# The row of the token shift by a load of its own, and the token mix by halves, in an eight-core network kernel

### Which function is being tuned?

```python
xn = _ln(x, ln1_w, ln1_b)
sx = _token_shift(xn, state[:, 1])        # state is ctx: row 1 of each sequence comes before token 0
xxx = jnp.tanh((xn + sx * maa_x) @ maa_w1).reshape(b, l, 5, 1, EXTRA_MAA)     # the first lora product
xxx = jnp.matmul(xxx, maa_w2).reshape(b, l, 5, E)                            # the second
x5 = xn[:, :, None] + sx[:, :, None] * (maa_stack + xxx)                      # five mixed inputs
w = jnp.exp(-jnp.exp(time_decay + jnp.tanh(x5[:, :, 1] @ decay_w1) @ decay_w2))
r, k, v, g = ...                          # four 256x256 products of the mixed inputs
...                                       # the recurrence over 64 tokens, group norm, Wo, then a second shift
```

### What was edited?

Row 1 of each sequence of ctx is loaded from memory straight into xs by two DMAs of ScalarE's queue, one per half of the channels, ahead of all else there. The lora matrices are loaded in two pieces: the first matrix ahead of ctx, the others behind it. ScalarE signals each half of xs by itself; VectorE makes the shift in two halves of the tokens and z in two halves of the channels, each half of z with a signal. The first lora product takes its four matmuls in the order of the halves of z, into two banks instead of one. ctx is turned behind it, in another bank, and copied behind the tanh. The orders in TAKE are changed for all engines.

```diff
 TAKE = {
     "tensor":
-        "aaaaakaaaaakkaaaaarkkrarikrekkrerreerkkrkkrkrkskskkfkhfkkhkfkkheffhfhhfkhfhbbkkkkkkkbkkkkkkbkkkbkbbb"
+        "aaaaaaaakakaaaaaaarekrkkrakrikrerrkrererkkrkskskkfkhfkhkkfkkheffhhfhkkfhkfhkbbkkkkkkbkkkkkkkbkkkbkbbb"
...
     "scalar":
-        "aaaakaaaaakesiaiekakssskefkehfhefewhfhwkwxbxkbxbkbbbwxxwkwfhkxfhxkwfwhwkfxhxwkqwqwqwlxlqqwpllqwvvllp"
+        "aaaaaaaaakaeiikeeskaessskfhfekhekfhwfxhwkxbwkbkbbbwxxbwxkfkwhxfhxkwfhwwkfhwkxqwqxlwxqlqwqlplqvvwplxl"
...
+    row_dram = ctx[:, 1, :].rearrange("b (c p) -> c p b", p=P)
...
-        PA = Steps(sem("tensor_a_steps"), ["x 0", "x 1", "ctx", "lora in"] + [f"lora out {i}" for i in range(MIX)]
+        PA = Steps(sem("tensor_a_steps"), ["x 0", "x 1", "lora in", "ctx"] + [f"lora out {i}" for i in range(MIX)]
...
             load(cols_in, (consts_sb[:, :FIRST_CONSTS], consts[:, :FIRST_CONSTS]))
+            load(lora_1_in, (lora_sb[:, 0:LORAW["w1m"]], lora[:, 0:LORAW["w1m"]]))
             load(c_in, (cin, ct))
-            load(lora_in, (lora_sb, lora))
+            load(lora_in, (lora_sb[:, LORAW["w1m"]:], lora[:, LORAW["w1m"]:]))
...
-                yield "ctx"
-                pe.wait_ge(c_in, 16)
-                turn_tiles(A0, cin).then_inc(PA.sem, PA.one("ctx"))
                 yield "stay warm"
                 for _ in range(STAY_WARM_PRODUCTS):
                     mm(ps[:, KB, 0:T], idle[:, 0:P], idle[:])
                 yield "lora in"
-                pe.wait_ge(lora_in, 16)
-                pe.wait_ge(AA.sem, AA.at("ctxT"))
-                pe.wait_ge(VA.sem, VA.at("z"))
-                for c in HALVES:
+                pe.wait_ge(lora_1_in, 16)
+                for c in HALVES:
+                    pe.wait_ge(VA.sem, VA.at(f"z {c}"))
                     mm(ps[:, A0, 0:T], w1m[:, c, 0:P], z[:, c, :], c == 0, c == 1)
-                for c in HALVES:
-                    last = mm(ps[0:LORA, A0, T:], w1m[:, c, P:P + LORA], z[:, c, :], c == 0, c == 1)
+                    last = mm(ps[0:LORA, B1, 0:T], w1m[:, c, P:P + LORA], z[:, c, :], c == 0, c == 1)
                 last.then_inc(PA.sem, PA.one("lora in"))
-
+                yield "ctx"
+                pe.wait_ge(c_in, 16)
+                turn_tiles(VB3, cin).then_inc(PA.sem, PA.one("ctx"))
                 for i in range(MIX):
                     yield f"lora out {i}"
                     if i == 0:
                         pe.wait_ge(AA.sem, AA.at("th"))
+                        pe.wait_ge(lora_in, 16)
...
-                    affine_turned(xs, bank, "ln1_w", "ln1_b", j)
-                act.wait_ge(PA.sem, PA.at("ctx"))
-                act.copy(xs[:, :, :, 0:1], seq2(chan(A0))[:, :, :, 1:2]).then_inc(AA.sem, AA.one("xs"))
-                yield "ctxT"
-                for c in HALVES:
-                    last = act.copy(placed(ctxT[:, c, :]), by_seq(chan(A0)[:, c, :]))
-                last.then_inc(AA.sem, AA.one("ctxT"))
+                    affine_turned(xs, bank, "ln1_w", "ln1_b", j).then_inc(AA.sem, AA.one(f"xs {j}"))
                 yield "th"
                 act.wait_ge(PA.sem, PA.at("lora in"))
                 act.activation(th[:, 0, :], ps[:, A0, 0:T], ACT.Tanh)
-                act.activation(th[0:LORA, 1, :], ps[0:LORA, A0, T:], ACT.Tanh).then_inc(AA.sem, AA.one("th"))
+                act.activation(th[0:LORA, 1, :], ps[0:LORA, B1, 0:T], ACT.Tanh).then_inc(AA.sem, AA.one("th"))
+                yield "ctxT"
+                act.wait_ge(PA.sem, PA.at("ctx"))
+                for c in HALVES:
+                    last = act.copy(placed(ctxT[:, c, :]), by_seq(chan(VB3)[:, c, :]))
+                last.then_inc(AA.sem, AA.one("ctxT"))
...
+            for c in HALVES:
+                act.dma_start(xs[:, c, :, 0:1], row_dram[c].unsqueeze(2), allow_slow_non_contiguous=True).then_inc(row_in, 16)
             act.wait_ge(cols_in, 16)
...
-                yield "z"
+                yield "shift"
+                ve.wait_ge(row_in, 32)
+                ve.wait_ge(PA.sem, PA.at("x 1"))
+                for j in range(J):
+                    two = slice(2 * j, 2 * j + 2)
+                    ve.wait_ge(AA.sem, AA.at(f"xs {j}"))
+                    ve.tensor_tensor(seq2(sx)[:, :, two], xs[:, :, two, 0:L], xs[:, :, two, 1:], ALU.subtract)
+                ve.drain()
                 ve.wait_ge(cols_in, 16)
-                ve.wait_ge(AA.sem, AA.at("xs"))
-                ve.wait_ge(PA.sem, PA.at("x 1"))
-                ve.tensor_tensor(seq2(sx), xs[:, :, :, 0:L], xs[:, :, :, 1:], ALU.subtract)
-                ve.drain()
-                mixed(z, sx, xs, "maa_x").then_inc(VA.sem, VA.one("z"))
+                for c in HALVES:
+                    ve.scalar_tensor_tensor(seq(z[:, c, :]), seq(sx[:, c, :]), vec("maa_x", c), xs[:, c, :, 1:], ALU.mult, ALU.add)                        .then_inc(VA.sem, VA.one(f"z {c}"))
```

More of the change, by code:

```diff
@@ L85 @@
     "tensor":
-        "aaaaakaaaaakkaaaaarkkrarikrekkrerreerkkrkkrkrkskskkfkhfkkhkfkkheffhfhhfkhfhbbkkkkkkkbkkkkkkbkkkbkbbb"
-        "kfkhkkkkkfkkhfhkkkkkkkfkhfkkhkkkfkkkhkkkkqqqllqqllpqvllqpoovqpollvopovokookkkkfkkkkhkkkqqlqlqqllpqvl"
-        "qpollvoqpolvopovooolfhlllllllllllll",
+        "aaaaaaakakaaaaaaarekrkkrakrikrerrkrererkkrkskskkfkhfkhkkfkkheffhhfhkkfkhfhkbbkkkkkkbkkkkkkkbkkkbkbbb"
+        "kfkhkkkkkfkkhfhkkkkkkkfkhkfhkkkkkfkkhkkkkqqlqlqqllpqvllpoqovqpollvokpovokkookkkkfkhkkkkqqlqlqqllpqvl"
+        "lqpolvoqpolvopovooolfhlllllllllllll",
     "scalar":
-        "aaaakaaaaakesiaiekakssskefkehfhefewhfhwkwxbxkbxbkbbbwxxwkwfhkxfhxkwfwhwkfxhxwkqwqwqwlxlqqwpllqwvvllp"
-        "xxqvvpqxllvvwxpxvwvxxwkfwhxwqwkqwqxllqwqpwllqvvqxlwplxvvqlxpxlvvpwxvxvxwfhxllll",
+        "aaaaaaaaakaeiikeeskaessskfhfekhekfhwfxhwkxbwkbkbbbwxxbwxkfkwhxfhxkwfhwwkfhwkxqwqxlwxqlqwqlplqvvwplxl"
+        "wqxvvpqxllvwvxpvxvwkxxwfhwwkxqqwlwqlxqwqpllwqvvqplwlvxxvlxqplvvxxpwxvvxwxfhllll",
     "vector":
-        "aaaaeaaaaaearrrrrkrrrrrrrkrrrrarkssfkhfkfhhffhfhhfhkbbbkbbkbbfhkfhfkhfhkfhfkfhhklklllpllpllvpvvvllpv"
-        "vvvlffhkhlklllpllplvvlplvvlpvvvvlfhfhllll",
+        "aaaaeaaaaaaerrrrrkrrrrrrrrrrrkrsaskfhfkfhhffhhfhfkhkbbbkbkbbbkfhfhfkhfhkfhkfhfhklklllpllpvllvpvvllpv"
+        "vvvlfhfhklklllpllpvlvlplvvlpvvvvlfhfhllll",
     "gpsimd":
-        "akkedaaarrrrrrrrresswewxxxwwwbbxwxxwwlxlwxwxwwwwwxxxxxwxwxxlwlwxwwwxwwxwxxxxxwllwxx",
+        "akkedaararrrrrrrresswexwxwxwxxbbwxwwwllxwwwxwwxxwxwxxwxxwxxllwwwxwwwxwwxxxxxxxxllww",
 }
@@ L346, in program @@
         DVE_ADDS = (1, 3)
-        PA = Steps(sem("tensor_a_steps"), ["x 0", "x 1", "ctx", "lora in"] + [f"lora out {i}" for i in range(MIX)]
+        PA = Steps(sem("tensor_a_steps"), ["x 0", "x 1", "lora in", "ctx"] + [f"lora out {i}" for i in range(MIX)]
                    + ["k", "decay in", "v", "decay out", "r", "g"])
-        AA = Steps(sem("scalar_a_steps"), ["xs", "ctxT", "th", "kT", "dl", "v hi", "decay e", "wsh", "rT", "vT", "gate tanh"])
-        VA = Steps(sem("vector_a_steps"), ["xn 0", "xn 1", "z"]
+        AA = Steps(sem("scalar_a_steps"), ["xs 0", "xs 1", "th", "ctxT", "kT", "dl", "v hi", "decay e", "wsh", "rT", "vT", "gate tanh"])
+        VA = Steps(sem("vector_a_steps"), ["xn 0", "xn 1", "z 0", "z 1"]
                    + [n for i in range(MIX) for n in [f"mixp {i}"] + [f"mix {i}"] * (i in DVE_ADDS)] + ["v lo", "gate"])
@@ L384, in program @@
             h_lo_made fc1_made gelu_made fc2_made x_done""".split()}
+        row_in, lora_1_in = sem("ctx_row_loaded"), sem("first_lora_loaded")
         block = stack.enter_context(nc.Block())
```

### Where does the old version spend its time?

How to read it: one execution, slowest core, us unless ns; L and a number is a source line. 1 busy time by engine, 2 the same in 40 slices (tenths; PEclk the granted TensorE clock), 3 DMA queues, 4 the chain that set the end, 5 groups by cost and what they waited for, 6 DMA issues and landing times.

```text
span 218.2 us, 5480 instructions; the slowest of 8 cores (215.4 to 218.2 us)
## 1 busy us (share of the span) xinstructions
PE 205.4 (94%) x2147; PEld 178.9 (82%) x2147; DVE 130.3 (60%) x275; ACT 120.9 (55%) x270; POOL 98.9 (45%) x95
## 2 busy tenths in 40 slices
PE   7799999999999999998989999989999999887994
PEld 6467776878888898988789998978889999776983
DVE  3549489782976495657632883656448767554400
ACT  2412417046354357649587885674787877454810
POOL 4344344471110644573759354258676264065300
PEclk9999999999998999999999899999999999999998
DMA  6994959334468355434587503356556112641101
GB/s 123 326 278 132 337 118 221 41 87 50 128 175 261 64 129 144 114 112 124 74 158 157 142 3 99 105 126 147 204 141 137 70 51 56 192 142 52 51 0 48
DMA packets 15370, 27.92 MB, mean 128 GB/s; under 512 B 2896, under 2 KB 5856, under 8 KB 15088
## 3 DMA queue, kind: packets, MB, share of 16 engines
q1 hardware_dynamic: 15200, 27.04, 48.4%
q0 software_dynamic: 144, 0.52, 1.0%
HBM read 27.28 MB, written 0.28 MB: 126 GB/s over the span
## 4 chain that ended last, share of the span: by engine, by line
PE 56%; DVE 16%; DMA 8%; ACT 8%; issue 4%; DVEq 3%; POOL 1%; SPq 1%; ACTq 0%
PE ps L473 53%; DMA raw<-in_qow 3%; DMA second_area<-in_ctx 3%; DMA raw<-in_fc 2%; ACT probs L1101 2%; DVE c_lo L1564 2%; ACT v_hi L1115 1%; DVE second_area L1553 1%; DVE r L1549 1%; POOL w_lo L1656 1%; ACT second_area L1115 1%; DVE red L1473 1%; DVE first_area L1333 1%; ACT w_hi L1239 1%; DVE second_area L1503 1%
## 5 line engine op out<-in xcount | busy, mean ns | idle before, releaser
L1656 POOL TENSOR_TENSOR w_lo<-raw,w_hi 128x512 fp32r<-128x512 f32 x54 | 69.1, 1294 | 61.9 <-ACT w_hi L1239 59.1
L1239 ACT CAST w_hi<-raw 128x512 fp32r<-128x512 f32 x54 | 32.8, 625 | 11.7 <-PE ps L473 7.1
L473 PE MATMUL ps<-first_area 128*128 128x256 f32 (+5 forms) x108 | 21.5, 374 | 0.9 <-DVE first_area L1277 0.9
L1564 DVE SCALAR_TENSOR_TENSOR c_lo<-ps,consts_sb,spread 128x256 fp32r<-128x256 f32 x32 | 13.3, 477 | 12.6 <-ACT spread L1225 12.5
L473 PEld LDWEIGHTS ps<-first_area 128*128 128x128 f32 (+4 forms) x108 | 15.9, 185 | 5.3 <-issue 2.8
L1177 ACT COPY kT<-ps 128x512 f32<-128x512 f32 x16 | 9.5, 591 | 19.2 <-PE ps L473 19.1
L1575 POOL TENSOR_TENSOR rs<-mv,minus_half 128x1 f32<-128x1 f32 x14 | 7.8, 559 | 20.9 <-DVE mv L1268 18.4
L1205 ACT ACTIVATE second_area<-ps,consts_sb 128x256 f32<-128x256 f32 x32 | 13.4, 472 | 4.8 <-PE ps L473 4.6
L1624 POOL TENSOR_TENSOR first_area<-first_area 128x512 f32<-128x512 f32 x8 | 10.2, 1272 | 9.8 <-DVE first_area L1333 8.3
L473 PE MATMUL ps<-ctxT,kv_ring 128*128 128x256 f32 x56 | 14.5, 388 | 0.0
L473 PE MATMUL ps<-v_hi,w_hi 128*128 128x256 f32 x80 | 13.9, 295 | 0.6 <-ACT v_hi L1115 0.6
(11 more groups left out here) (185 smaller groups left out, 456.0 us busy)
## 6 DMA issues: line engine op xcount, KB each, us to landing
raw<-in_qow SPq DMA_DIRECT2D x32, 256.0 KB, 4.8
raw<-in_kvw SPq DMA_DIRECT2D x18, 256.0 KB, 6.4
kv_ring<-in_kvw SPq DMA_DIRECT2D x7, 512.0 KB, 5.3
vb<-value_biases SPq DMA_DIRECT2D x16, 128.0 KB, 6.0
raw<-in_fc SPq DMA_DIRECT2D x8, 256.0 KB, 3.5
second_area<-in_sq SPq DMA_DIRECT2D x1, 1024.0 KB, 7.7
first_area<-in_sq SPq DMA_DIRECT2D x1, 1024.0 KB, 10.6
consts_sb<-in_consts SPq DMA_DIRECT2D x1, 834.0 KB, 5.0
```

Of the source, the lines that this page charges most:

```text
L473: return pe.matmul(out, lhsT, rhs, start=start, stop=stop, **kw)
L1239: act.copy(w_hi[half][:, n % SPLIT_RING], raw_half(n, half)).then_inc(s[f"hi_made_{half}"], 1)
L1564: last = ve.scalar_tensor_tensor(lo, mixed_values[m % 2][:, :, hd, :], col[:, at:at + 1], hi.bitcast(F32), ALU.add, ALU.subtract)
L1656: gp.tensor_tensor(w_lo[half][:, n % SPLIT_RING], raw_half(n, half), w_hi[half][:, n % SPLIT_RING].bitcast(F32), ALU.subtract)\
```

### What were the times without the change?

| | |
|---|---|
| median of 3 runs | 219.9 us (218.83 to 221.03) |
| the profiled execution's own time | 220.0 us |
| its span on the slowest core, core 2 | 218.2 us (all cores 215.4 to 218.2) |
| busy: TensorE, its weight loads | 205.4 us (94%), 178.9 us (82%) |
| busy: VectorE, ScalarE, GpSimd | 130.3 us (60%), 120.9 us (55%), 98.9 us (45%) |
| moved by DMA | 27.92 MB, mean 128 GB/s |
| granted TensorE clock, die 0, die 1 | 0.983, 1.000 |
| chain that ended last, by engine | TensorE 56%, VectorE 16%, DMA 8%, ScalarE 8%, issue 4%, VectorE's queue 3% |

### What happened to the run time?

The kernel after took 225.37 us (median of 4 executions, 221.42 to 229.39) against 219.37 us before (218.71 to 221.03): slower.

What follows compares the result with a forecast made beforehand. It took a chain up to the first lora product, not TensorE, as the bound. A 0.85 us head start less 0.3 for the row's load gave 0.55, perhaps 0.9 in all: 219.0 us, range 217.2 to 220.6.

Steps and rivals of the forecast that it cites:

- the price of the row's load: At the start: loading the row as 1,024 four-byte elements beside x delays x and the whole chain by 0.1 to 0.5 us.
- the net head start of 0.85 us: At the first lora product: starting 1.5 us sooner, less 0.66 us for turning ctx inside the busy stretch, leaves about 0.85 us.
- The way to the slower side that I named: Row lands after x's chain or delays x over 1.5 us; first product after 10.75 us, about 221 us; slower by over 1%: 0.08.
- I had counted 1.5: At the first lora product: with the row loaded directly, it could start near 9.25 us instead of 10.75, 1.5 us sooner.
- the 0.66 us for turning ctx: Behind the first lora product: ctx is still to be turned, now inside TensorE's busy stretch, costing 0.66 us.
- I had kept 2.08: First lora product: its two pairs take 2.08 us, the wait for the second z hidden, ending near 11.3 instead of 12.83.
- the rewoven order: Changed orders of all engines: worth little, because TensorE is already full in these stretches.

### Why was the prediction wrong?

I forecast 219.0 us, slightly faster, and it took 225.4 us in the median. The step that failed first was the price of the row's load: I said that 1,024 pieces of four bytes would delay x by 0.1 to 0.5 us, and the chain with it. I had worked this out from nothing measured. x came 0.47 us later, but the first lora product 1.8 us: it started at 11.24 us on average, and at 9.40 with the row's loads taken out. The step that failed next was the net head start of 0.85 us: it didn't come even without the row.

- **The scattered row is the main cause.** With its two loads taken out and all else left as in the kernel after, the kernel took 220.8 us instead of 225.4, and no execution of ten was above 221.7. Added to the kernel before, where nothing reads it, the scattered load alone raised 219.3 us to 225.3. Loaded by the same queue in 8 pieces of 512 bytes instead of 1,024 of four, it cost nothing (220.6 us against 220.8 without it). So neither the bytes nor the second queue count, but the cutting into small pieces.
- **What it delays.** My estimate for x itself was near (0.47 us over the eight cores). What I did not follow was the load behind x in SyncE's queue: the first constants with the identity matrix came at 7.0 to 8.6 us instead of 4.0 to 5.1, and x can't be turned without them. The row, issued first of all, landed at 7.65 to 11.05 us. The way to the slower side that I named, that the scattered row holds the DMA engines and lands later than x's chain, was right in what it does and not in how: the engines were busy with the row for only 4.7% of 12 us. I gave it 0.08.
- **The clock made late loads expensive.** On one core TensorE stood idle for 3.03 us, and from 14.1 to 31.2 us it ran at half the clock, 1.2 GHz, while busy throughout; that core ended at 225.9 us where the seven others took 215.9 to 220.1. Two of these were at half the clock too, one from 8.6 to 12.0 us and one from 7.9 to 11.4, with waits of 2.65 and 2.93 us for the constants; the five whose longest wait was 1.64 us stayed at full clock. The Trainium skill, page "TensorE: Matmul & The Clock Gate", section "Why this matters for your kernels", advises against long idle gaps between bursts of matmuls if throughput is not to drop; the trace of these three cores agrees, though one core of the kernel without the row fell near its end with no wait longer than 0.96 us before. With more products on idle data the clock stayed at 1.00 from 12 to 35 us on all cores and four executions took 221.8 to 224.5 us, but no late row occurred in the profiled one, so this link is read from the trace and supported, not proven.
- **The head start came, and the end did not move by it.** Without the row, the first lora product started at 9.40 us on average instead of 10.54, 1.1 us sooner, where I had counted 1.5. I turned this into a net gain of 0.85 us at the end; measured was a ratio of 1.0056, about 1.2 us slower. My own sum leaves little of it: besides the 0.66 us for turning ctx, the split product takes 2.40 us instead of 2.08, because its matmuls now alternate between 128 and 32 columns of weights; I had kept 2.08. That is 1.1 - 0.66 - 0.32, about 0.15 us. By the end of L0, the last copy of x2, nothing was left: 70.2 us against 69.7 on cores 4 to 7, whose clock was 1.00 up to there. The further 0.6 us or so within L0 I did not locate.
- **The orders are not worth little.** I said that the rewoven order should be worth little, as TensorE is full in these stretches. In the kernel before, the new orders alone cost half a per cent (ratio 1.0053): TensorE idles 0.73 us for tanh, and L0 ends at 71.6 us instead of 69.7 on the same four cores. In the new arrangement the old orders cost more (1.0152 against 1.0056 with the new ones): the second lora product stands behind a key product that waits for the later copy of ctx. As I read it, the later ctx takes from TensorE the work that had filled the wait for tanh, and the new orders repair most of that and not all.
- **Much of the rest is clock.** Without the row, 41 of 80 core spans had a mean clock under 0.998, against 6 of 152 in the kernel before. The cores at full clock were 0.4 us longer than before, all cores together 1.1 us. Near the end of the profiled execution one of TensorE's waits, at about 197 us, is at least 0.71 us on all cores, where it was some 0.37 before, and two of the eight then fell to half the clock (one from 200.2 to 203.6 us). That the one brings the other is argued, not tested, and so is that the new orders lengthen the wait.

The kernel without the row and the kernel before with the new orders only were timed beside runs of the kernel before of 219.29 and of 220.54 us. Against these the mean span of the cores is 1.1 us longer in either, as the ratios say. One thing stays open: the arrangement with the old orders loses 3 us more behind L0 (149.7 against 146.8 us), in code that the change doesn't touch; I did not find where.

### What carries over to other kernels?

Price a DMA by its number of pieces as well as its bytes, and look at what is issued beside and behind it: a 4 KB load of four-byte pieces at the start held up the first loads behind x by microseconds. A value already brought in by a wide load, and copied from there, can be the cheaper one even if it arrives later. Before counting an earlier start as a gain, ask what work filled the wait that follows it, whether that work is still ready then, and what the chain waits for once the wait you remove is gone. After a change of order, look at the granted clock of every core over the whole span, not only at the stretch that you changed.

### What did the runs show of the hardware?

- The 1,056 packets of the row kept the DMA engines busy for 4.7% of 12 us, that is 9.0 us of engine time (0.047 x 12 x 16), or 8.5 ns each, and yet held up the loads behind x for some 2.5 to 5 us. In these stretches the DMA engines were not full: in the first 6 us of the slow core they were busy for 32%, where they were busy for 62% on core 2 before. And SyncE's issue of one 32 KB load took 2.95 us there, 4.11 us in the kernel before with the row added, against 0.43 us. A long issue alone is no sign of scattered pieces: the kernel before has one of 2.95 us too, for a 512 KB load at 6.61 us. The delay lies ahead of the engines' data movement, where issues become packets, as I read it; the runs don't show the place.
- The Trainium skill, page "DMA: Bandwidth & Descriptors", section "Anatomy of one DMA — SWDGE (gpsimd) path", calls the generation of descriptors "small, variable" and says that many can be emitted before the cost shows. The section is on GpSimd's path; for these loads from ScalarE's queue the measurement decides, and 1,024 pieces cost microseconds, at whatever step. The same page, section "Issuing engines are not separate DMA queues", says that loads of several engines run on the same 16 DMA engines and interleave; the trace of the slow core agrees, where the packets of both queues run on these engines in the same 12 us (50.4% and 4.7% of their time).
- The effect varies from core to core in one execution: the constants came at 6.98 us on one and at 8.64 on another, the row at 7.65 to 11.05 us. A metric that takes the slowest core pays the worst of eight draws.
- The granted clock fell to 0.50 with waits of different length: one of 2.65 to 3.03 us on three cores of the kernel after, and on one core of the kernel without the row with none over 0.96 us, the last two of 0.72 us within 2 us. On the slow core of the kernel after it stayed there from 14.1 to 31.2 us, with TensorE busy throughout; on another core of the same execution it was back after 12.0 us.
